# 208 list scatters moved from behind the scores' walk into it, one behind each chunk's four gathers

## The chip, the cores and the metric

The kernel runs on one core of a Trainium2 chip. The metric is the device time of one execution in microseconds (us); before the change it is 8403.33, the median of three runs (8403.28 to 8412.75).

## The reference, cut to what matters

A four-layer graph network on 6250 nodes of 128 features with 106250 directed edges (`src`, `dst`, sorted by `dst`). Each layer normalises the features, transforms them and adds up rows over the edges. The change touches the second layer (attention) and prepares the third (typed convolution):

```python
# second layer, four heads
e = leaky_relu(a_src[src] + a_dst[dst], 0.2)          # the scores
e_exp = exp(e - segment_max(e, dst)[dst])
alpha = e_exp / (segment_sum(e_exp, dst)[dst] + 1e-16)
out = segment_sum(xw[src] * alpha, dst) + bias
x = x + lif_25_steps(out) + h
# third layer, t = edge type: one sum by dst, one sum by src
aggA = segment_sum(x[src] * m_t, dst)
aggB = segment_sum(x[dst] * m_t, src)
```

The sum by `src` needs the edges in order of `src`. The kernel sorts them itself: it works out a place for each edge and writes the pair (key, source) to that place of a list in HBM. These writes are the scatters of the change.

## The kernel before, in words

The edges stand in 832 tiles of 128, one edge per partition; 4 tiles are a chunk, so there are 208 chunks. A ring of 4 chunk buffers (`GATHERED`) takes the rows that GpSimd (POOL) fetches from a table in HBM, one indirect DMA for each tile. Each engine has its own program, and semaphores join them. The order of POOL's program is fixed by hand in `@block.gpsimd`:

- `walk("l0", ...)`, the first layer's 832 gathers;
- `scatter(range(EARLY))`, the first 96 of the 832 scatters into `list_dram` (L612), after a wait for the places;
- `walk("g1", ...)`, **the scores' walk**: 832 gathers of `gat_tab` rows (features and source scores, 528 bytes each; L599). Ahead of a chunk POOL waits until its buffer is free (`wk.free`). VectorE copies the source scores out (L1598), SyncE (SP) writes the chunk's rows on to `gat_rows` (L529), and VectorE hands the buffer back once that has landed (`kept`, L1601);
- `scatter(range(EARLY, MIDDLE))`, 336 scatters;
- a wait for the end of the attention sums (`walks["gb"].added`), then `scatter(range(MIDDLE, NT))`, the last 400;
- `walk("l2", ...)` over `typed_tab` once that is stored, then three more walks.

A scatter writes 8 bytes for each of 128 edges. Ahead of each sixteenth tile POOL waits for the batch of sixteen two batches back (`listed`). The whole list is read back by SP (L554) before the second sum of the third layer.

Beside the scores' walk ScalarE and TensorE spread the destination scores over the edges (L977 to L992, L762), paced by VectorE. When the walk is over, VectorE and TensorE find the maximum of each segment, and then the **attention sums** begin (`aggregate("gb", ...)`): SP brings the kept chunks back from `gat_rows` (L544), ScalarE exponentiates (L1015), VectorE weighs (L1657), makes the one-hot matrices (L1281) and adds (L1303), and TensorE multiplies (L710). POOL has no gathers in that stage. After it follow the 25 spiking steps, with the typed tables made beside them (stored by SP, L550).

Of the kernel before, what the change touches and what calls it, by code (L numbers as in the profile page):

```python
# [58 lines left out]
def program(nc, x, src, dst, etype, weight, w0, b0, w1, att_src, att_dst, b1,  # L59
# [15 lines left out]
    NCH = NT // CT  # L75
# [6 lines left out]
    XW = D + HEADS  # L82
# [12 lines left out]
    assert NB <= BUCKETS - 2  # L95
    BATCH = 16
    EARLY = 6 * BATCH
    MIDDLE = EARLY + 21 * BATCH
    assert NT % (2 * BATCH) == 0
    NBP = NB + 1  # L100
    NP3 = 3
# [1 line left out]
    def dram(name, shape, dt=F32):  # L103
        return nc.dram_tensor(name, shape, dt, kind="Internal").ap()
# [3 lines left out]
    gat_tab = dram("gat_tab", (NB * P, XW))  # L108
# [8 lines left out]
    with ctx:  # L117
        def sb(name, shape, dt=F32):
            return ctx.enter_context(nc.sbuf_tensor(name, shape, dt))
# [36 lines left out]
        SRCI = sb("SRCI", [P, NT], I32)  # L156
# [415 lines left out]
        @block.gpsimd  # L572
        def _(pool):
            pool.memset(ONE[:, :], 1.0).then_inc(s_const, 1)
            pool.memset(IDENT[:, :], 0.0).then_inc(s_const, 1)
            pool.memset(LOWER[:, :], 1.0).then_inc(s_const, 1)
            pool.iota(IOTA[:, :], pattern=[[1, NBP * P]], base=0, channel_multiplier=0,
                      allow_small_or_imprecise_dtypes=True).then_inc(s_const, 1)
            pool.iota(PB[:, :], pattern=[[P, NBP]], base=0, channel_multiplier=1,
                      allow_small_or_imprecise_dtypes=True).then_inc(s_const, 1)  # L580
            pool.wait_ge(s_const, 3)
            pool.affine_select(out=IDENT[:, :], in_=IDENT[:, :], compare_op=ALU.not_equal, fill=1.0,
                               base=0, pattern=[[-1, P]], channel_multiplier=1).then_inc(s_const, 1)

            pool.affine_select(out=LOWER[:, :], in_=LOWER[:, :], compare_op=ALU.is_gt, fill=0.0,
                               base=0, pattern=[[-1, P]], channel_multiplier=1).then_inc(s_const, 1)
            pool.iota(KCOL[:, :], pattern=[[1, BUCKETS]], base=0, channel_multiplier=0,
                      allow_small_or_imprecise_dtypes=True).then_inc(s_const, 1)
            pool.iota(CHUNK_AT[:, :], pattern=[[1, 1]], base=0, channel_multiplier=CE,
                      allow_small_or_imprecise_dtypes=True).then_inc(s_const, 1)  # L590

            def walk(name, table, width, rows):

                wk = walks[name]
                for c in range(NCH):
                    u = c % RING
                    pool.wait_ge(wk.free, c + 1)
                    for t in range(CT):
                        pool.indirect_dma_start(out=G3[:, u * CT + t, 0:width], out_offset=None, in_=table,  # L599
                                                in_offset=bass.IndirectOffsetOnAxis(  # L600
                                                    ap=rows[:, c * CT + t:c * CT + t + 1], axis=0),
                                                ).then_inc(wk.gathered[u], 16)

            pool.wait_ge(s_stored, 16)
            walk("l0", row_tabs[0], D, SRCI)
            def scatter(tiles):

                for t in tiles:
                    turn, k = divmod(t // BATCH, 2)
                    if t % BATCH == 0 and turn:  # L610
                        pool.wait_ge(listed[k], turn * (16 * BATCH))
                    pool.indirect_dma_start(out=list_dram,  # L612
                                            out_offset=bass.IndirectOffsetOnAxis(ap=PLACE[:, t:t + 1], axis=0),
                                            in_=REC[:, 2 * t:2 * t + 2], in_offset=None).then_inc(listed[k], 16)

            pool.wait_ge(placed, 1)
            scatter(range(EARLY))
            pool.wait_ge(s_stored, 16 * (NG + 1))
            walk("g1", gat_tab, XW, SRCI)
            scatter(range(EARLY, MIDDLE))  # L620
            pool.wait_ge(walks["gb"].added, NCH + 2)
            scatter(range(MIDDLE, NT))

            for k in range(SLOTS):
                pool.wait_ge(typed_stored[k], 16 * len(range(k, NB, SLOTS)))
            walk("l2", typed_tab, D, KEYI)
            pool.wait_ge(nb_stored, 16 * (NB + 1))
            walk("l2b", typed_b_tab, D, PLACE)
            pool.wait_ge(s_stored, 16 * (2 * NG + 1))
            walk("l3a", row_tabs[1], D, SRCI)  # L630
            pool.wait_ge(s_stored, 16 * (3 * NG + 1))
            walk("l3b", row_tabs[2], D, SRCI)
# [1160 lines left out]
```

## Time and profile before

| | |
|---|---|
| time, median of three runs | 8403.33 us |
| the profiled execution: time, span | 8408.54 us, 8406.8 us |
| busy share: PE, PEld, DVE, ACT, POOL | 42%, 35%, 38%, 13%, 70% |
| chain that ended last, shares | POOL 30%, PE 22%, issue 21%, DVE 13%, DMA 7% |
| granted TensorE clock, mean | 0.546 |

The span is the time from the first to the last instruction; PE is TensorE's matmuls, PEld its weight loads, DVE VectorE, ACT ScalarE, POOL GpSimd, SP SyncE. An indirect DMA on POOL is busy while POOL makes it up, not until its data land. "issue" is time in which an engine waited for nothing that the profile shows. In span time the scores' walk runs from 1554.8 to 2593.4, the attention sums from about 2660 to 3340.9, and the third layer's first walk from 3950.9.

### The profile page before, as it was taken

The numbers are of one execution on the slowest core, as the hardware profiler recorded it, in microseconds if no ns is written. First come the engines' busy times: TensorE is split into PE (matmuls) and PEld (weight loads), VectorE is DVE, ScalarE is ACT, GpSimd is POOL, SyncE is SP. The second block draws the span as 40 slices with busy tenths as digits, with TensorE's granted clock in tenths as the row PEclk, the third lists the DMA queues.
The fourth block names the chain that finished last, engine by engine and source line by source line (L and its number), as shares of the span: only waits on it lengthen the run. The fifth ranks groups of instructions, "written<-read, shape, count | busy, mean of one in ns | idle before, by whom it ended". The sixth has DMA issues, their size and how long they took to land.

```text
span 8406.8 us, 91850 instructions
## 1 busy us (share of the span) xinstructions
PE 3558.5 (42%) x14814; PEld 2930.8 (35%) x14815; DVE 3209.3 (38%) x6992; ACT 1118.0 (13%) x1899; POOL 5856.3 (70%) x5837
## 2 busy tenths in 40 slices
PE   1354443100003665442555554444445545454443
PEld 1344332100002565111444444444444444344442
DVE  4434566300004556993222222222243333433335
ACT  1000001333331111772000000000010000100001
POOL 0577777777777740787777777777757777477774
PEclk7555555555555666565555555555555555555555
DMA  1212111455553322001222221111122222122221
GB/s 39 53 51 50 44 45 32 98 135 134 135 134 80 84 82 71 19 27 34 64 65 64 63 58 51 51 51 51 51 53 52 53 52 52 48 52 52 53 52 47
DMA packets 335300, 521.81 MB, mean 62 GB/s; under 512 B 121172, under 2 KB 187560, under 8 KB 335200
## 3 DMA queue, kind: packets, MB, share of 16 engines
q0 software_dynamic: 186368, 330.08, 16.8%
q1 hardware_dynamic: 148831, 190.78, 7.5%
q14 instruction: 85, 0.69, 0.0%
q8 instruction: 16, 0.26, 0.0%
HBM read 421.31 MB, written 99.13 MB: 62 GB/s over the span
## 4 chain that ended last, share of the span: by engine, by line
POOL 30%; PE 22%; issue 21%; DVE 13%; DMA 7%; DVEq 6%; ACT 1%; SPq 1%; ACTq 0%; POOLq 0%
POOL GATHERED L599 23%; PE PS L710 21%; POOL list_dram L612 7%; DMA GATHERED<-gat_tab,SRCI 3%; DVE OH L1287 3%; DVE OH L1281 2%; DVEq L307 2%; DMA gat_rows<-GATHERED 2%; DVE EX L1487 1%; DVE T L1092 1%; DVE SM L1102 1%; DMA GATHERED<-row_tab,SRCI 1%; DVEq L312 1%; DVEq L1303 1%; DMA GATHERED<-typed_tab,KEYF 1%
## 5 line engine op out<-in xcount | busy, mean ns | idle before, releaser
L710 PE MATMUL PS<-GATHERED,OH 128*128 128x128 f32 (+1 forms) x10240 | 2594.9, 435 | 2894.6 <-issue 1012.1
L710 PEld LDWEIGHTS PS<-GATHERED,OH 128*128 128x128 f32 x10240 | 2256.2, 324 | 3289.6 <-issue 1462.0
L599 POOL DMA_INDIRECT GATHERED<-row_tab,SRCI x2496 | 2462.6, 987 | 1159.4 <-issue 736.3
L612 POOL DMA_INDIRECT list_dram<-REC,PLACE x832 | 968.2, 1164 | 537.3 <-DVE ACC L1303 276.4
L599 POOL DMA_INDIRECT GATHERED<-typed_b_tab,PLACE x832 | 822.5, 989 | 261.8 <-issue 236.5
L599 POOL DMA_INDIRECT GATHERED<-typed_tab,KEYF x832 | 811.0, 975 | 253.6 <-issue 238.6
L599 POOL DMA_INDIRECT GATHERED<-gat_tab,SRCI x832 | 785.0, 944 | 253.6 <-issue 203.3
L1287 DVE TENSOR_SCALAR OH<-IOTA,DSTF,WF 128x128 f32 x2048 | 583.7, 360 | 378.8 <-issue 350.2
L1303 DVE TENSOR_TENSOR X<-X,PS 128x128 f32 x512 | 147.4, 288 | 1386.5 <-PE PS L710 1386.3
L710 PE MATMUL PS<-T,OH 128*128 128x132 f32 x2048 | 446.6, 396 | 246.8 <-DVE OH L1281 92.5
L1303 DVE TENSOR_TENSOR T<-T,PS 128x128 f32 x512 | 146.9, 287 | 1016.5 <-PE PS L710 1015.1
L710 PEld LDWEIGHTS PS<-T,OH 128*128 128x128 f32 x2048 | 402.1, 292 | 291.3 <-DVE OH L1281 192.4
L762 PE MATMUL PS<-AMP,EQ 128*128 x832 | 56.4, 177 | 968.2 <-DVE EX L1574 952.6
L1303 DVE TENSOR_TENSOR ACC<-ACC,PS 128x129 f32 (+1 forms) x512 | 148.2, 289 | 637.1 <-PE PS L710 635.6
L1281 DVE TENSOR_TENSOR OH<-IOTA,DSTF 128x512 f32 (+1 forms) x512 | 355.7, 695 | 90.4 <-issue 81.8
L762 PEld LDWEIGHTS PS<-AMP,EQ 128*128 128x128 bf16 x832 | 38.3, 107 | 986.4 <-issue 986.4
L903 ACT ACTIVATE H<-T,DINV 128x128 f32<-128x128 f32 x98 | 29.9, 394 | 2103.3 <-DVEq L56 2103.3
L1574 DVE TENSOR_REDUCE EX<-PS 128x48 f32 x208 | 43.2, 208 | 684.7 <-issue 684.7
L841 PE MATMUL PS<-ACC,WSB 128*128 128x448 bf16 x350 | 146.1, 518 | 282.2 <-ACT ACC L1020 282.2
L1281 DVE TENSOR_TENSOR OH<-IOTA,REC 128x512 f32 (+1 forms) x256 | 178.1, 696 | 185.4 <-issue 183.2
L1281 DVE TENSOR_TENSOR OH<-IOTA,SM 128x512 f32 (+1 forms) x256 | 177.7, 694 | 175.6 <-issue 172.8
L977 ACT ACTIVATE SCR<-ROWI,SM 128x512 bf16<-128x512 int16 x208 | 150.0, 721 | 632.7 <-DMA ROWI<-dst_rows 629.1
(263 smaller groups left out, 3071.0 us busy)
## 6 DMA issues: line engine op xcount, KB each, us to landing
gat_rows<-GATHERED SPq DMA_DIRECT2D x208, 264.0 KB, 2.2
GATHERED<-gat_rows SPq DMA_DIRECT2D x208, 264.0 KB
GATHERED<-row_tab,SRCI POOLq DMA_INDIRECT x2496, 2.5
ROWI<-dst_rows SPq DMA_DIRECT2D x208, 128.0 KB, 3.6
list_dram<-REC,PLACE POOLq DMA_INDIRECT x832
GATHERED<-gat_tab,SRCI POOLq DMA_INDIRECT x832
GATHERED<-typed_tab,KEYF POOLq DMA_INDIRECT x832, 2.5
GATHERED<-typed_b_tab,PLACE POOLq DMA_INDIRECT x832, 2.5
```

Of the source, the lines that this page charges most:

```text
L307: eng.load(regs[p], table[0:1, bass.ds(c * REGS, REGS)])
L312: return [eng.snap(r, min_val=0, max_val=b) for r, b in zip(counts[p] + regs[p][2:], names)]
L599: pool.indirect_dma_start(out=G3[:, u * CT + t, 0:width], out_offset=None, in_=table, in_offset=bass.IndirectOffsetOnAxis(ap=rows[:, c * C ...
L612: pool.indirect_dma_start(out=list_dram, out_offset=bass.IndirectOffsetOnAxis(ap=PLACE[:, t:t + 1], axis=0), in_=REC[:, 2 * t:2 * t + 2], ...
L710: last = mm(bank(p)[:, 0:r.shape[1]], onehot(p, t), r, start=(t == 0), stop=(t == CT - 1))
L762: last = mm(bank(k)[:, t * AW:(t + 1) * AW], onehots_[:, t * P:(t + 1) * P], AMP[:, bass.ds(b * AW, AW)], start=True, stop=True)
L841: last = mm(SPIKES[:, k, :], IDB, SPK[t % 2][:, k * (GB * D // 2):(k + 1) * (GB * D // 2)], start=(t == 0), stop=(t == LIF_T - 1))
L977: nc.scalar.activation(SCRB[:, CE:2 * CE], ROWI[:, u * CE:(u + 1) * CE], ACT.Abs, bias=NODE[:, bass.ds(first, 1)], scale=float(FAR)).then_ ...
L1092: step(v.tensor_tensor(o, a, b, op))
L1281: return v.tensor_tensor(onehot(p, 0, CT).rearrange("p (t w) -> p t w", t=CT), IOTA[:, bass.ds(b * P, P)].rearrange("p (o w) -> p o w", o= ...
L1287: last = v.tensor_scalar(onehot(p, t), IOTA[:, bass.ds(b * P, P)], DSTF[:, bass.ds(c * CT + t, 1)], weights[:, bass.ds(c * CT + t, 1)], AL ...
L1303: return v.tensor_tensor(dest, dest, bank(p)[:, 0:F], ALU.add)
```

## The change

One scatter goes behind the four gathers of each chunk of the scores' walk, 208 in all. The scatters behind the walk fall from 336 to 128; `MIDDLE` stays 432 (96 + 208 + 128), so the last 400 are the same ones at the same place. The order of the tiles is unchanged, and so are the waits for each batch.

```diff
-    MIDDLE = EARLY + 21 * BATCH
+    BESIDE = EARLY + NCH
+    MIDDLE = BESIDE + 8 * BATCH
...
-            def walk(name, table, width, rows):
+            def walk(name, table, width, rows, beside=None):
                 for c in range(NCH):
...
+                    if beside:
+                        beside(c)
...
-            walk("g1", gat_tab, XW, SRCI)
-            scatter(range(EARLY, MIDDLE))
+            walk("g1", gat_tab, XW, SRCI, lambda c: scatter([EARLY + c]))
+            scatter(range(BESIDE, MIDDLE))
```

## Rows read from the trace of the kernel before

**Rows 1.** Page, part 4: chain that ended last, shares of the span by line.
```profile
POOL GATHERED L599 23%; PE PS L710 21%; POOL list_dram L612 7%; DMA GATHERED<-gat_tab,SRCI 3%; DVE OH L1287 3%; DVE OH L1281 2%; DVEq L307 2%; DMA gat_rows<-GATHERED 2%; DVE EX L1487 1%; DVE T L1092 1%; DVE SM L1102 1%; DMA GATHERED<-row_ta
```

**Rows 2.** Page, costliest groups: line, engine, count, busy, mean ns, idle before.
```profile
L612 POOL DMA_INDIRECT list_dram<-REC,PLACE x832 | 968.2, 1164 | 537.3 <-DVE ACC L1303 276.4
L599 POOL DMA_INDIRECT GATHERED<-gat_tab,SRCI x832 | 785.0, 944 | 253.6 <-issue 203.3
```

**Rows 3.** Timeline of POOL around the scores' walk: start, us, instruction, idle before.
```profile
1553.52 0.96 POOL L612 DMA_INDIRECT list_dram<-REC,PLACE  x1 [0.30 <-issue]
1554.79 0.99 POOL L599 DMA_INDIRECT GATHERED<-gat_tab,SRCI  x1 [0.30 <-issue]
1556.09 0.96 POOL L599 DMA_INDIRECT GATHERED<-gat_tab,SRCI  x1 [0.31 <-issue]
1557.35 0.94 POOL L599 DMA_INDIRECT GATHERED<-gat_tab,SRCI  x1 [0.30 <-issue]
...
2592.18 0.94 POOL L599 DMA_INDIRECT GATHERED<-gat_tab,SRCI  x1 [0.30 <-issue]
2593.43 1.00 POOL L612 DMA_INDIRECT list_dram<-REC,PLACE  x1 [0.30 <-issue]
2594.73 0.98 POOL L612 DMA_INDIRECT list_dram<-REC,PLACE  x1 [0.30 <-issue]
```

**Rows 4.** Groups by line and shape, 1560 to 2590, inside the scores' walk.
```profile
L599 POOL DMA_INDIRECT GATHERED<-gat_tab,SRCI x826 | 779.3, 943 | 251.8 <-issue 201.5 <-DVEq L1601 50.3
L1598 DVE COPY T<-GATHERED 128x16 f32 x207 | 37.3, 180 | 243.3 <-DMA GATHERED<-gat_tab,SRCI 239.6 <-issue 3.7
```

**Rows 5.** Chain of waits, 1556 to 1600: start, us, what.
```profile
1593.56 3.59 DMA GATHERED<-gat_tab,SRCI
1597.34 2.16 DMA gat_rows<-GATHERED
1599.80 0.94 POOL GATHERED L599
```

**Rows 6.** Timeline of POOL, end of the attention sums.
```profile
3063.55 0.97 POOL L612 DMA_INDIRECT list_dram<-REC,PLACE  x1 [0.30 <-issue]
3340.92 0.97 POOL L612 DMA_INDIRECT list_dram<-REC,PLACE  x1 [276.41 <-DVE ACC L1303]
```

**Rows 7.** Timeline of POOL, from the last scatters to the third layer's walk.
```profile
3949.59 0.96 POOL L612 DMA_INDIRECT list_dram<-REC,PLACE  x1 [0.30 <-issue]
3950.86 0.99 POOL L599 DMA_INDIRECT GATHERED<-typed_tab,KEYF  x1 [0.30 <-issue]
3952.16 0.96 POOL L599 DMA_INDIRECT GATHERED<-typed_tab,KEYF  x1 [0.31 <-issue]
```

**Rows 8.** Timeline of SP, 3650 to 4000: the last stores of the typed table.
```profile
3668.29 187.72 SPq L550 DMA_DIRECT2D typed_tab<-GATHERED  x28
```

**Rows 9.** Timeline, early scatters: one beside a long VectorE instruction, then thirteen.
```profile
1437.70 6.69 DVE L1099 SCALAR_TENSOR_TENSOR T<-ACC,SM 128x6272 f32<-128x6272 f32 x1
1438.70 6.54 POOL L612 DMA_INDIRECT list_dram<-REC,PLACE  x1 [0.30 <-issue]
1445.54 0.96 POOL L612 DMA_INDIRECT list_dram<-REC,PLACE  x1 [0.30 <-issue]
...
1460.83 0.97 POOL L612 DMA_INDIRECT list_dram<-REC,PLACE  x1 [0.31 <-issue]
```

**Rows 10.** Groups by line and shape, 2700 to 3060: attention sums, scatters beside them.
```profile
L612 POOL DMA_INDIRECT list_dram<-REC,PLACE x261 | 279.1, 1069 | 82.3 <-issue 82.3
L1281 DVE TENSOR_TENSOR OH<-IOTA,DSTF 128x512 f32 x135 | 93.6, 694 | 3.0
L1303 DVE TENSOR_TENSOR ACC<-ACC,PS 128x132 f32 x134 | 38.7, 289 | 116.8 <-PE PS L710 115.9 <-issue 0.4
```

**Rows 11.** The same, 3070 to 3330: attention sums, no scatters.
```profile
L1281 DVE TENSOR_TENSOR OH<-IOTA,DSTF 128x512 f32 x100 | 69.2, 692 | 2.2
L1303 DVE TENSOR_TENSOR ACC<-ACC,PS 128x132 f32 x100 | 28.9, 289 | 77.1 <-PE PS L710 76.5 <-issue 0.2
```

## The prediction

> **What bounds the kernel now.** I read the chain that ended last first. POOL's indirect DMAs lead it: L599, the gathers, 23% of the span, and L612, the scatters, 7% [rows 1]. L612's 7% say that some scatters are on the path, but not which. The groups tell that a gather of the scores' walk keeps POOL for 0.944 us and a scatter for 1.164 us in the mean, and that POOL once sat idle for 276.4 us ahead of a scatter, until VectorE's L1303 was done [rows 2].
>
> Three stretches decide, so next comes POOL's timeline. In the scores' walk the first gather starts at 1554.79, the third at 1557.35, the last (number 832) at 2592.18 [rows 3]. Over the 829 steps from the third on that is 1034.83/829 = 1.248 us from one to the next: 0.944 busy and 0.30 between. The groups inside the walk show no other gap: 251.8 us of idle for 826 gathers is 0.305 each [rows 4]. VectorE, on the other side, waits for the gathers' data (239.6 of 243.3 us ahead of L1598). So POOL's issue is the bound of this stage, 208 chunks of 4 x 1.248 = 4.993 us.
>
> The chain within the walk seems to say otherwise: a gather of 1593.56 that takes 3.59 us to land, the store of its chunk's rows (1597.34, 2.16 us), and then POOL at 1599.80 [rows 5]; these landings are the 3% and 2% of DMA in the whole chain [rows 1]. But the gap ahead of POOL's instruction is no longer there than anywhere. Buffers tell why. The last gather of a chunk starts 3 x 1.25 = 3.74 us after the first, lands 3.59 later, and 2.65 after that (1599.80 - 1597.15) the buffer is back: 9.98 us. Four chunks pass in 19.97, so a buffer is free 10 us before it is wanted, and that event merely fell into one of POOL's 0.30 us gaps.
>
> In the attention sums the scatters stand beside other work. The last of the 336 is issued at 3063.55; then POOL waits until 3340.92 for the end of the sums [rows 6]. They end long before the stage does. Then the 400 scatters run up to 3949.59, and the gathers of the third layer start at 3950.86 with no wait between [rows 7], though SP's last typed store was issued by 3856 (3668.29 + 187.72) [rows 8]. So those 400 are on the path, and the change leaves them where they are.
>
> **What the change removes, adds and moves.**
>
> *Added in the walk.* 208 scatters are issued by the engine that bounds the stage. The one behind the last chunk follows the last gather, so 207 stand ahead of a gather that the scores wait for. An undisturbed scatter takes 1.274 us of POOL's time: from 1445.54 to 1460.83 there are 12 steps, 15.29/12 [rows 9]. That gives 207 x 1.274 = 264 us.
>
> *The switching.* Where gathers follow a scatter the first two took 0.99 and 0.96 us instead of 0.944, at both places that have it without a pause [rows 3, 7], and the first scatter behind gathers 1.00 instead of 0.97 [rows 3]. Start to start these are 1.30 for the scatter (2593.43 to 2594.73), 1.30 and 1.26 for the two gathers (1554.79 to 1557.35). A new chunk is then 1.30 + 1.30 + 1.26 + 2 x 1.248 = 6.356 us, 1.363 more than 4.993, and 207 x 1.363 = 282 us. The trace has no stretch in which the two kinds alternate; the extra could be a first-use cost that goes away. I bound it by 264 (none) and 282 (every time), and take 282, since all the rows at a switch show it.
>
> A scatter could also be dearer. Beside the attention sums it took (279.1 + 82.3)/261 = 1.385 us [rows 10]. A VectorE instruction of 6.69 us held one for 6.54 [rows 9]. In the walk VectorE's work is small (L1598 is 0.18 us), and gathers average 0.943 there [rows 4], so I take the undisturbed price; 207 x (1.385 + 0.089) = 305 us is the upper end. Below nothing is excluded: POOL issues in order and already does nothing else there.
>
> *The waits that move along.* Each sixteenth scatter waits for the batch two back, whose last tile is 17 scatters earlier. Beside the sums the mean gap of 0.315 us (82.3/261), those waits included, is hardly over the 0.30 between any two instructions [rows 10]; in the walk 17 scatters are over 100 us. Cost: nothing. Queued behind it would be the gathers of the next chunk and through them SP's stores, VectorE's copies and the scores.
>
> *The scatters' writes.* They go into the same queue as the gathers. If a gather's landing is later by a few us, the 10 us in hand (15 with the longer chunk: 25.4 - 10) cover it, save behind the last gather, where it is a few us once.
>
> *Removed behind the walk.* From 2593.43 on 128 scatters are left instead of 336. The stretch from the walk's end to the first sums sees the same overlap as before, as more than it holds are left. In the sums VectorE adds 134 times in 360 us with scatters (2.687 us each) and 100 times in 260 without (2.600) [rows 10, 11]. The 208 scatters cover 208 x 1.385 = 288 us; that is 288/2.687 = 107 adds, and 107 x 0.087 = 9 us won. Ends: 0 (the two stretches add up different edges, so the difference may be theirs) and 18, twice the reading. POOL's longer idle time ahead of 3340.92 is worth nothing: L1303 ends that wait, not the scatters [rows 6].
>
> *Sum.* 8408.54 (the profiled execution, 1.74 of it around its span) + 282 - 9 = 8681.5. That execution is 5.2 over the median of the runs, so against the median 8403.33 the forecast is 8676 us, 3.2% slower.
>
> **A rule against the trace.** Beside the sums VectorE's one-hot (L1281, two inputs in SBUF) takes 694 ns with scatters and 692 without [rows 10, 11]; so scatters cost VectorE's instructions next to nothing, while VectorE's 6.69 us did hold a scatter [rows 9]. The Trainium skill ("SBUF — State Buffer", SBUF: two separate sides) calls the port pair that the two engines share an exclusive lock: whoever starts first has it for the whole instruction, and a VectorE instruction with two inputs in SBUF can be the one that waits for a POOL instruction. By that rule taking scatters out of the sums could be worth far more than 9 us; the rows show the lock one way only. It is a rival below.
>
> **The rivals.**
>
> *No extra at a switch.* Then the walk grows by 264: 8403 + 264 - 9 = 8658. For it: alternation within 6 us is not what the rows show, they show a change after long runs. Against: second instructions are late too. 0.31.
>
> *A dearer scatter*, 305 us: 8699. For it: DMA is busier in the walk. Against: the gathers do not stretch there [rows 4]. 0.06.
>
> *Landings become the bound.* The batch waits bound a scatter's landing only by 17 x 1.385 = 23.5 us. If a gather behind one landed that late, a buffer cycle would be 3.85 + 23.5 + 2.65 = 30.0 us, a chunk 7.5 instead of 6.356, and 208 x 1.14 = 238 us more: 8914. It decides from a landing of 25.4 - 3.85 - 2.65 = 18.9 us, against 3.59 now [rows 5]. 0.03. The Trainium skill ("DMA: Bandwidth & Descriptors", Queues, rings and completion order) states that a DMA's count lands only after all earlier writes of that DMA engine, also those of other queues; that speaks for later landings, and no row here has a scatter's.
>
> *The scores' walk has room* (the other side). If POOL in truth waited for buffers, as the chain has it [rows 5], a scatter would fit into the wait ahead of each chunk, and only the 9 us would be left: 8394, not slower. It decides where the gap ahead of a chunk's first gather reaches 1.27 us; the rows have 0.30 [rows 3, 4]. 0.03.
>
> *POOL holds VectorE in the sums* (the lock). If each of the 208 had blocked VectorE for its 0.97 us, 202 us would come back in place of 9: 8676 - 193 = 8483. Against: 694 and 692 ns. 0.01.
>
> **How the numbers follow.** The forecast itself has 0.56, so 8676 is predicted. The range is 8640 to 8706: from 8658 less 18 for unlike executions to 8699 plus 7; it holds the forecast, the free switch and the dearer scatter, 0.93 together. A measurement of this kernel tells about 0.2%, 17 us, from no change. 8394 is within that: 0.03 for the same, of which I give 0.01 to faster. All other cases are slower: 0.97.
>
> **What would show it.** In the new profile POOL is solid through the walk, with steps of 6.27 to 6.36 us by chunk and 0.30 gaps; the walk takes about 1320 us instead of 1037; scatters within it stay near 0.97 to 1.00 us. The sums follow some 282 us later and are shorter by some 9; POOL's idle ahead of the last 400 grows to about 276 + 279 us (208 scatters fewer by 1.385 us, less the 9); and the stretch from the last 400 on has the old length. The forecast is wrong if gaps ahead of chunks grow (landings), if chunks stay at 4.99 us (room), or if the sums shrink by more than 20 us.

## The result and the profile after

The changed kernel takes 8680.96 us, the median of 8 runs (8674.78 to 8699.85), against 8413.15 for the kernel before, timed beside it (8403.28 to 8420.47). The ratio is 1.0323, with a 95% interval of 1.0312 to 1.0335: slower by 3.2%. The profiled execution took 8674.93 us with a span of 8673.1, 266.3 over the span before.

The forecast was 8676 us, the range 8640 to 8706. The mechanism was the one named. Two terms of the sum were wrong in size, and one of them was no effect of the change at all; the experiments were needed to see that.

First POOL's timeline in the middle of the scores' walk (start, us, instruction, idle before), where before only gathers stood [rows 3]:

```profile
2400.64 0.99 POOL L615 DMA_INDIRECT list_dram<-REC,PLACE  x1 [0.30 <-issue]
2401.93 0.97 POOL L600 DMA_INDIRECT GATHERED<-gat_tab,SRCI  x1 [0.30 <-issue]
2403.20 0.94 POOL L600 DMA_INDIRECT GATHERED<-gat_tab,SRCI  x1 [0.30 <-issue]
2404.45 0.94 POOL L600 DMA_INDIRECT GATHERED<-gat_tab,SRCI  x1 [0.31 <-issue]
2405.70 0.94 POOL L600 DMA_INDIRECT GATHERED<-gat_tab,SRCI  x1 [0.30 <-issue]
2406.95 0.99 POOL L615 DMA_INDIRECT list_dram<-REC,PLACE  x1 [0.30 <-issue]
...
2866.50 0.94 POOL L600 DMA_INDIRECT GATHERED<-gat_tab,SRCI  x1 [0.30 <-issue]
```

A chunk takes 2406.95 - 2400.64 = 6.31 us instead of 4.993. The gaps are 0.30 us as before: POOL still waits for nothing. A scatter is 0.99 busy, the first gather behind it 0.97, the second 0.94. The walk began at 1556.17, so from first to last gather it takes 1310.3 us, 272.9 more than the 1037.4 of before.

The groups inside the walk, 1560 to 2860, answer [rows 4]: idle is 0.305 us for each of POOL's instructions of either kind, and what has grown is VectorE's wait for the gathered rows, from 243.3 to 547.6 us.

```profile
L600 POOL DMA_INDIRECT GATHERED<-gat_tab,SRCI x824 | 782.9, 950 | 251.2 <-issue 251.2
L615 POOL DMA_INDIRECT list_dram<-REC,PLACE x206 | 203.4, 987 | 62.8 <-issue 62.8
L1601 DVE COPY T<-GATHERED 128x16 f32 x206 | 36.1, 175 | 547.6 <-DMA GATHERED<-gat_tab,SRCI 547.6
```

Then the shares of the chain that ended last, against [rows 1]:

```profile
POOL GATHERED L600 26%; PE PS L713 20%; POOL list_dram L615 9%; DVE OH L1290 2%; DVE OH L1284 2%; DVEq L308 2%; DVE EX L1490 1%; DVE T L1095 1%; DVE SM L1105 1%; DMA GATHERED<-typed_tab,KEYF 1%; DVEq L313 1%; DMA GATHERED<-row_tab,SRCI 1%; 
```

The scatters went from 7% to 9%: 9% of 8673 less 7% of 8407 is some 190 us. The gathers went from 23% to 26%, some 320 us, but that is not all lengthening: the landings of `gat_tab` rows and of `gat_rows`, 3% and 2% before, are gone from the chain, and gathers stand in their place, though the walk is as it was but for the scatters. In the chain of waits from 1590 to 1600 (start, us, what) no landing stands between POOL's instructions, as one did in [rows 5]:

```profile
1594.09 0.97 POOL GATHERED L600
1595.06 0.31 issue
1595.37 0.94 POOL GATHERED L600
1596.31 0.30 issue
1596.62 0.94 POOL GATHERED L600
1597.56 0.30 issue
1597.87 0.94 POOL GATHERED L600
1598.81 0.30 issue
1599.11 0.99 POOL list_dram L615
```

With another period the buffers come back at other moments, no longer in one of POOL's 0.30 us gaps. That is what the prediction said of the chain's claim: the landing had been put down as POOL's releaser by coincidence. The grouped run below bears it out: between its groups the chunks have the old period, VectorE's hand-back of a buffer (L1604 there) is again named ahead of 83 gathers, and the gap ahead of them is 25.3/83 = 0.305 us, as ahead of all others.

Last, POOL at the end of the attention sums, against [rows 6]:

```profile
3048.76 0.97 POOL L615 DMA_INDIRECT list_dram<-REC,PLACE  x1 [0.30 <-issue]
3050.03 1.13 POOL L615 DMA_INDIRECT list_dram<-REC,PLACE  x1 [0.30 <-issue]
3609.59 0.97 POOL L615 DMA_INDIRECT list_dram<-REC,PLACE  x1 [558.43 <-DVE ACC L1306]
```

The 208 scatters that are gone from here have left POOL idle for 558.4 us instead of 276.4. VectorE's last sum still ends that wait, so nothing is won by it. The last 400 scatters and all that follow have the old length: from the end of the sums to the third layer's first gather 611.1 us, 609.9 before.

### The profile page after: what moved, and what is told of

Read it like the earlier page. It is cut to its first block, busy times and chain, and to the rows that moved or that the text cites. A ratio compares the mean times of both kernels' runs of the same rounds, so it can differ in the third digit from the quotient of the medians.

```text
span 8673.1 us, 91850 instructions
## 1 busy us (share of the span) xinstructions
PE 3548.2 (41%) x14814; PEld 2917.4 (34%) x14815; DVE 3208.5 (37%) x6992; ACT 1117.8 (13%) x1899; POOL 5844.5 (67%) x5837
## 4 chain that ended last, share of the span: by engine, by line
POOL 35%; issue 21%; PE 21%; DVE 13%; DVEq 6%; DMA 3%; ACT 1%; SPq 0%; ACTq 0%; POOLq 0%
POOL GATHERED L600 26%; PE PS L713 20%; POOL list_dram L615 9%; DVE OH L1290 2%; DVE OH L1284 2%; DVEq L308 2%; DVE EX L1490 1%; DVE T L1095 1%; DVE SM L1105 1%; DMA GATHERED<-typed_tab,KEYF 1%; DVEq L313 1%; DMA GATHERED<-row_tab,SRCI 1%; DVEq L1306 1%; DVE T L1306 1%; DVE EX L1493 1%
## 5 line engine op out<-in xcount | busy, mean ns | idle before, releaser
L615 POOL DMA_INDIRECT list_dram<-REC,PLACE x832 | 954.5, 1147 | 815.2 <-DVE ACC L1306 558.4
```

Source lines behind the costliest of these rows:

```text
L615: pool.indirect_dma_start(out=list_dram, out_offset=bass.IndirectOffsetOnAxis(ap=PLACE[:, t:t + 1], axis=0), in_=REC[:, 2 * t:2 * t + 2], ...
```

## The experiments

What is compared is mostly the length of two stretches in the profile: the walk (first to last gather of `gat_tab`) and the sums' stretch (last gather to the end of the attention sums, where POOL's wait ends). In the kernel before they are 1037.4 and 748.7 us (2592.18 - 1554.79, 3340.92 - 2592.18), in the changed one 1310.3 and 743.1.

### Sixteen in a row

```diff
-lambda c: scatter([EARLY + c])
+lambda c: scatter(range(EARLY + c, EARLY + c + 16)) if c % 16 == 0 else None
```

> The changed kernel with the same 208 scatters in the walk, but sixteen in a row behind every sixteenth chunk (13 places, all ahead of the last gather) in place of one behind each. Theory (POOL's issue bounds the walk; a scatter is 1.275 us, and a switch of kind costs some 0.045 us in each of 208 places): the walk from first to last gather is 1037.4 + 208 x 1.275 + 13 x 0.09 = 1304 us, against 1310.3 with one behind each chunk; the rest is as there, so some 6 us less in all, 1.031 of before. Rival (a scatter hides where a chunk waits for its buffer, or costs by its writes delaying the gathers behind it): sixteen at once leave 20 us in which all four buffers come free, so the walk would gain or lose tens of us, and gaps would stand ahead of gathers.

Measured: the walk takes 1303.5 us, 6.9 less than with one behind each chunk, and the longest gap ahead of any of POOL's instructions in it is 0.32 us. The time is 8686.13 us (1.0329 of before, 1.0312 to 1.0347): no gain is to be seen in the whole. Its profiled execution is 8.4 us longer than the changed kernel's, although the walk is 6.9 shorter: the sums' stretch is 6.3 longer (749.4 against 743.1; see the repeats below), and the stretch behind the sums 8.6 longer (619.7 against 611.1), in which one scatter was held for 12 us (last section). POOL's timeline at one of the 13 places:

```profile
2061.58 0.95 POOL L600 DMA_INDIRECT GATHERED<-gat_tab,SRCI  x1 [0.30 <-issue]
2062.83 1.00 POOL L615 DMA_INDIRECT list_dram<-REC,PLACE  x1 [0.30 <-issue]
2064.13 0.98 POOL L615 DMA_INDIRECT list_dram<-REC,PLACE  x1 [0.30 <-issue]
2065.42 0.96 POOL L615 DMA_INDIRECT list_dram<-REC,PLACE  x1 [0.30 <-issue]
...
2081.95 0.97 POOL L615 DMA_INDIRECT list_dram<-REC,PLACE  x1 [0.30 <-issue]
2083.22 0.99 POOL L600 DMA_INDIRECT GATHERED<-gat_tab,SRCI  x1 [0.30 <-issue]
2084.51 0.96 POOL L600 DMA_INDIRECT GATHERED<-gat_tab,SRCI  x1 [0.30 <-issue]
2085.78 0.94 POOL L600 DMA_INDIRECT GATHERED<-gat_tab,SRCI  x1 [0.30 <-issue]
```

Two things follow. There is no room for a scatter anywhere in the walk, and no delay of the gathers behind it for which POOL would wait: 208 x 1.275 and the 13 switches give the length, wherever the scatters stand. And the price of a switch depends on what went before. After a run of sixteen scatters the second gather is still late (0.96), as it was in the rows of before; with one scatter in every chunk it is not (0.94), and the first has 0.97 instead of 0.99. So the extra is 1.320 - 1.275 = 0.045 us a chunk there, half of the 0.089 read at the ends of long runs.

### Half, and all

Behind every second chunk one (104, and 232 behind the walk); and all 336 in the walk, one or two behind each chunk.

```diff
-lambda c: scatter([EARLY + c])
+lambda c: scatter([EARLY + c // 2]) if c % 2 else None
```

> Half the change: a scatter behind every second chunk (104, of which 103 ahead of the last gather), the other 232 behind the walk. Theory (a fixed price for each scatter that POOL issues): walk 1037.4 + 103 x 1.32 = 1173 us; the attention sums win half of the 5.6 us; in all some 133 us over before, 1.016. Rival (room of some size in each chunk): less than half of the change's price, near nothing if the room is over 0.6 us a chunk.

```diff
-lambda c: scatter([EARLY + c])
+lambda c: scatter(range(EARLY + c * 336 // NCH, EARLY + (c + 1) * 336 // NCH))
```

> All 336 scatters in the walk, one or two behind each chunk, none behind it. Theory: 207 places at 1.32 us and some 127 seconds at 1.275 ahead of the last gather: walk 1037.4 + 273 + 162 = 1472 us; the attention sums run beside no scatter and win some 9 us against before; in all 426 us over before, 1.051. Rival (landings become the bound as more scatters stand in the queue): a chunk longer than its issue, with gaps over 0.30 us ahead of first gathers, and over 450 us in all.

Measured, one execution each: 8552.94 us with half and 8874.33 with all, beside 8409.53 for the kernel before. The walks are 1173.0 and 1481.0 us. With half the walk is as expected to the decimal: 135.6 us for 103 scatters, 1.317 each, against 272.9 for 207, 1.318 each. With all it is 443.6 for 334, 1.328 each, 9 us over the expectation, since a second scatter in a row costs a little (0.98 busy) and makes the switch back dearer again. So the price is the scatters' number times a nearly constant 1.32 us, and no gap in either walk is over 0.32 us.

The whole times are 143.4 and 464.8 us over before, more than the 133 and 426 expected, and the second is over the 450 that the rival of the late landings had named. But that excess is not in the walk, where the rival has it. In the profiled executions the sums' stretch is 0.8 us shorter with half and 10.0 longer with all than before, and the stretch behind the sums is 8.2 and 8.7 longer, with one held scatter in each (last section).

The gathers did not land later either. VectorE's copy of a chunk's scores waits for all four gathers of the chunk, so the time from the start of the last gather to the start of that copy is an upper bound of its landing. In the changed kernel, for the gather at 2405.70 shown above:

```profile
2408.48 0.17 DVE L1601 COPY T<-GATHERED 128x16 f32 x1 [2.96 <-DMA GATHERED<-gat_tab,SRCI]
```

That is 2.78 us, against 3.59 in [rows 5]. Over the 208 chunks the median is 3.56 us before, 2.73 after and 2.72 with all 336, and the longest 4.54, 3.96 and 3.92. The rival of the late landings falls by that: the prediction has it decide from 18.9.

The sums' stretch refutes the expectation: 747.9 us with half and 758.7 with none beside it, where the theory had some 739 for none. See below.

### A memset in place of the scatter

The scatters as before; in the walk, behind each chunk:

```diff
+def spare(c):
+    pool.wait_ge(s_spare, c)
+    pool.memset(SPARE[:, :], 0.0).then_inc(s_spare, 1)
...
+walk("g1", gat_tab, XW, SRCI, spare)
+scatter(range(EARLY, MIDDLE))
```

> The scatters as in the kernel before (336 behind the walk); in the walk a memset of 128x1024 floats on GpSimd behind each chunk's four gathers, which issues no DMA and touches nothing that is used. Theory (what counts is POOL's time): the memset holds POOL some 0.9 to 1.3 us (128x128 took 0.21), and the walk grows by 207 times its step, some 190 to 270 us; the attention sums as before. Rival (the scatters' writes in the gathers' queue are what costs): the walk stays near 1037 us and the time near before.

Measured: 8587.07 us in one execution, 177.5 over the kernel before. POOL's timeline in the walk:

```profile
2399.23 0.94 POOL L602 DMA_INDIRECT GATHERED<-gat_tab,SRCI  x1 [0.30 <-issue]
2400.18 0.96 POOL L626 MEMSET SPARE<- 128x1024 f32 x1
2401.31 0.95 POOL L602 DMA_INDIRECT GATHERED<-gat_tab,SRCI  x1 [0.17 <-issue]
...
2405.06 0.94 POOL L602 DMA_INDIRECT GATHERED<-gat_tab,SRCI  x1 [0.30 <-issue]
```

The memset is busy 0.96 us, but it follows the gather at once, and the next gather comes 0.17 behind it: a chunk is 2405.06 - 2399.23 = 5.83 us, 0.84 more than 4.993, and 207 x 0.84 = 174. The walk's 1209.7 us are 172.3 over, 0.832 a chunk; the sums' stretch, 755.3, makes up about the rest. I had counted a gap of 0.30 around it, so the expected 190 to 270 was too much; that the walk grows by its step, with no DMA at all, is what the experiment was for. POOL's time is the price, not the scatters' writes.

### No scatter beside the sums

```diff
-    MIDDLE = EARLY + 21 * BATCH
+    MIDDLE = EARLY
```

> The kernel before with its 336 scatters moved the other way, behind the attention sums (736 there, none in the walk and none beside the sums). Theory: the walk stays at 1037.4 us; from the last gather to the end of the sums it is 748.7 less some 9 us, which is all that scatters beside the sums cost; the 336 stand on the path behind the sums at 1.274 us each, 428 us, so the third layer's walk starts some 419 us later and the time is near 8830. Rival (POOL's scatters hold VectorE in the sums): the sums shorten by 100 us or more.

Measured: 8844.44 us in one execution; the walk is 1037.5 us. The sums' stretch is 750.8 us, 2 longer than with 336 scatters beside it, not 9 shorter. Behind the sums the 736 scatters take 1043.1 us up to the third layer's first gather, against 609.9 for 400: 433 us for the 336, 1.29 each. That is near the expected 428.

The windows of [rows 10, 11] can be laid on this trace as they are, since its sums begin within 0.3 us of those of before. First 2700 to 3060, now without scatters:

```profile
L1281 DVE TENSOR_TENSOR OH<-IOTA,DSTF 128x512 f32 x134 | 92.7, 692 | 2.8
L1303 DVE TENSOR_TENSOR ACC<-ACC,PS 128x132 f32 x134 | 38.7, 289 | 117.3 <-PE PS L710 116.5 <-issue 0.6
```

Then 3070 to 3330:

```profile
L1303 DVE TENSOR_TENSOR ACC<-ACC,PS 128x132 f32 x99 | 28.6, 289 | 81.3 <-PE PS L710 81.1
```

VectorE adds 134 times in the first window, exactly as with 261 scatters beside it. The first part is the slower one without scatters too, so the term of 9 us in the prediction is no gain from fewer scatters. What then makes this stretch 743, 749, 751 or 759 us long?

### The same kernels once more

Four of these kernels were profiled a second time, unchanged.

> The kernel before, profiled once more. Disputed is what sets the length from the walk's last gather to the end of the attention sums: 748.7 us with 336 scatters beside them, 743.1 with 128, but 758.7 and 750.8 with none. Theory A (TensorE's granted clock, which falls out otherwise in each execution, sets it): a second execution of the same kernel gives another length, anywhere from 743 to 759. Theory B (a property of the kernel, scatters included): 748.7 again, within 2 us. The walk is 1037.4 us by both.

> The changed kernel, profiled once more. Theory A: the stretch from the last gather to the end of the sums is not 743.1 again, but somewhere between 743 and 759. Theory B: 743.1 again, within 2 us. The walk is 1310.3 us by both.

> The kernel with no scatters in the walk or beside the sums, profiled once more. Theory A: the stretch comes out other than 750.8, between 743 and 759. Theory B: 750.8 again, within 2 us.

> The kernel with all 336 scatters in the walk, profiled once more. Theory A: the stretch comes out other than 758.7, between 743 and 759, and longer where the granted clock is lower. Theory B: 758.7 again, within 2 us. The walk is 1481.0 us by both.

Measured (8409.25, 8676.39, 8840.36 and 8859.99 us); the sums' stretch in us, by kernel:

| scatters beside the sums | first profile | second profile |
|---|---|---|
| 336 (the kernel before) | 748.7 | 741.9 |
| 128 (the changed kernel) | 743.1 | 741.9 |
| 0 (736 behind the sums) | 750.8 | 743.7 |
| 0 (all 336 in the walk) | 758.7 | 744.1 |

The stretch does not repeat, and it does not go with the number of scatters; the walk repeats within 1.3 us (1038.4, 1311.6, 1038.4, 1482.0). Three of the four stretches moved by 6.8 to 14.6 us, which speaks for theory A, though two second profiles lie at 741.9, under its 743; the changed kernel alone came back within the 2 us of theory B. But the second profiles were all taken on one chip, and not on those of the first profiles of the last two kernels, so the difference between first and second can belong to the chip as well as to the execution. On that one chip the four stretches lie within 2.2 us, and those with 336 and with 128 scatters beside the sums are the same to 0.1 us. Busy time by engine shows where it sits. From the first sums to their end, kernel with all 336 in the walk, first profile (stretch, us, then busy us of PE, PEld, DVE, ACT, POOL, the granted clock, DMA share, GB/s):

```profile
3108.00:3795.90 687.90, 454.87 (x2048) 409.63 (x2048) 385.16 (x720) 109.40 (x255) 0.00 (x0) 0.63 0.30 81
```

The same kernel, second profile:

```profile
3110.00:3783.50 673.50, 436.30 (x2048) 391.97 (x2048) 385.11 (x720) 109.42 (x255) 0.00 (x0) 0.67 0.30 83
```

The kernel before, first profile:

```profile
2663.00:3340.90 677.90, 446.56 (x2048) 402.07 (x2048) 385.73 (x720) 109.40 (x255) 310.35 (x291) 0.65 0.30 83
```

The kernel before, second profile:

```profile
2669.00:3340.50 671.50, 434.19 (x2048) 390.86 (x2048) 385.03 (x720) 109.41 (x255) 310.64 (x291) 0.67 0.32 84
```

VectorE is busy for 385 us in all four. TensorE takes 434 to 455 us for the same 2048 matmuls, and the stretch is long where the granted clock is low: 0.63 with 687.9 us, 0.65 with 677.9, 0.67 with 673.5 and 671.5. This holds for all nine kernels' first profiles too (0.63 to 0.66, the longest stretch again the one with 0.63). At the same clock of 0.65 the sums' stretch is 748.7 us with 336 scatters beside it, 749.4 with 128 (the grouped run) and 750.8 with none. The clock goes between its two levels, 1.2 and 2.4 GHz, and its mean over the sums is not the same in all executions. The two parts of one trace whose rates of adds the prediction compared [rows 10, 11] differ in it as well: 0.63 from 2700 to 3060, 0.68 from 3070 to 3330. No run sets the clock by itself, so that it sets the length is read from executions side by side, and what makes it differ, the execution or the chip, is not settled.

### More scatters beside the sums

The other experiments point the other way: POOL has idle time beside the sums [rows 6], the last 400 scatters are on the path [rows 7], and the typed tables leave some 95 us [rows 7, 8]. So, from the kernel before:

```diff
-    MIDDLE = EARLY + 21 * BATCH
+    MIDDLE = EARLY + 26 * BATCH
```

> The kernel before with 80 of the last 400 scatters moved ahead, into the 276 us in which POOL idles beside the attention sums (416 behind the walk, 320 after the sums). Theory: beside the sums a scatter costs some 0.03 us, 2 us in all; the third layer's walk then starts when both the 320 scatters (about 3845) and the typed tables (last store issued about 3856) are done, near 3862 instead of 3951: 89 us less, about 8320, 0.989 of before. Rival (the typed tables come later with POOL's scatters out of their way, or the sums pay 0.3 us a scatter): under 65 us won.

and with `33 * BATCH`:

> The same with 192 moved (528 behind the walk, 208 after the sums), which just fills POOL's idle time. Theory: the sums pay some 5 us; the scatters after them end near 3660, so the typed tables set the start of the third layer's walk, near 3865: about 86 us less than before and no better than with 80. Rival (POOL's scatters slow the spiking steps): the typed tables are ready earlier and more than 95 us are won.

Measured: 8316.80 us (0.9892 of before, 0.9876 to 0.9909) and 8321.23 us (0.9892, 0.9876 to 0.9909), both beside 8413.77. Either beats both kernels, by the 1.1% that was expected. The sums' stretch is 753.5 us with 416 scatters beside it and 753.9 with 528, against 750.8 with none on the same chip: some 3 us at most for 528 scatters, where 5 were expected. POOL's timeline at the start of the third layer, with 80 moved:

```profile
3863.86 0.96 POOL L612 DMA_INDIRECT list_dram<-REC,PLACE  x1 [0.30 <-issue]
3865.13 0.97 POOL L612 DMA_INDIRECT list_dram<-REC,PLACE  x1 [0.30 <-issue]
3866.40 0.99 POOL L599 DMA_INDIRECT GATHERED<-typed_tab,KEYF  x1 [0.30 <-issue]
```

And with 192:

```profile
3687.47 1.30 POOL L612 DMA_INDIRECT list_dram<-REC,PLACE  x1 [0.30 <-issue]
3865.95 0.98 POOL L599 DMA_INDIRECT GATHERED<-typed_tab,KEYF  x1 [177.18 <-DMA typed_tab<-GATHERED]
```

With 80 the scatters end just behind the typed tables and still set the start; with 192 POOL waits 177.2 us for the tables, and the start is the same to 0.5 us. That is the new bound. Both starts are 84 to 85 us earlier than before; the rest of the 97.0 and 92.5 us won lies behind them, where the work is the same and executions differ by some us. SP's last typed stores with 192 moved, against [rows 8]:

```profile
3607.02 256.76 SPq L550 DMA_DIRECT2D typed_tab<-GATHERED  x35
```

The last was issued by 3863.78, 515.0 us behind the end of the sums (3348.77); before, with 400 scatters beside the spiking steps in place of 208, it was 515.1 (3856.01 - 3340.92). So POOL's scatters don't slow the spiking steps that make the tables.

## Why the prediction was right, and where it was not

- **POOL's issue bounds the walk, and a scatter there costs its whole issue:** shown. Half, one, all, grouped, and a memset each lengthen the walk by POOL's own time, and no gap in a walk with scatters is over 0.32 us.
- **The scatter's price, 1.274 us:** shown by the grouped run, whose walk is 208 x 1.275 and 13 switches over that of before, within 1 us.
- **The switching, 0.089 us a chunk:** too large. It was read at the ends of long runs; in alternation it is 0.045. The walk grew by 273 us, not 282, halfway between the forecast and the rival with no extra at all (264).
- **The sums shorter by 9 us:** wrong. The step was to put a difference between two parts of one execution down to the scatters, though the clock differed between them as well (0.63 and 0.68). Without any scatters the first part has the same 134 adds in 360 us. The first pair of profiles even seemed to bear the term out (748.7 and 743.1), but the second pair has 741.9 twice. In the second profiles, all on one chip, the stretch is no shorter without scatters either (743.7 and 744.1).
- **The two misses cancelled, which is luck.** 282 - 9 made 273, and the walk alone is 272.9. The medians differ by 267.8, the interval is about 262 to 282, the rest being what executions differ by. The kernel before, too, was 8413.15 this time and not the 8403.33 from which the forecast counts.
- **The idle time ahead of the last 400 scatters, 276 + 279:** 558.4 us measured, worth nothing.
- **The chain's landings:** coincidence, as read from the 0.30 us gaps; they left the chain when the period changed.
- **The rivals.** Room in the walk falls by the walks' linear growth. Landings as a bound fall by the landings: 4.54 us at the longest before, 3.96 after, where 18.9 was needed. (In that rival's sum the first three gathers of a chunk were put at 3.85 us; the prediction's own steps give 1.30 + 1.26 + 1.25 = 3.81, which changes nothing.) A dearer scatter falls: 0.987 us in the walk. That POOL holds VectorE falls too: in the same window L1281 takes 694 ns beside scatters and 692 with none, and sums with none beside them are no shorter.
- **The Trainium skill's two rules.** By the exclusive lock that the Trainium skill states ("SBUF — State Buffer", SBUF: two separate sides) the sums could have gained from fewer scatters; no run shows it. By the ordering of a count behind all earlier writes that the Trainium skill states ("DMA: Bandwidth & Descriptors", Queues, rings and completion order) a gather behind a scatter could land later; by the times to VectorE's copy (2.73 us in the median, 3.56 before) it did not.

## What to carry to other kernels

An instruction is hidden only on an engine that has idle time in that very stage: here the same 208 issues cost 1.32 us each beside one stage and at most a few us in all beside the next. Moving work earlier is worth something only if what stands behind it on the path gets shorter, so look for the stretch in which those instructions themselves end the wait (the last 400 here) and for idle time of their engine ahead of it. And before a rate read from two parts of one trace goes into a sum, compare the granted clock of the two, or the same stretch of a second execution.

## What the runs showed of the hardware that was not expected

A scatter can be held for long by VectorE work that has no long instruction in it. In the spiking steps VectorE runs one 0.6 us instruction behind the other. Scatters go along with them at 1.30 us each, but in the grouped run one that started out of step took 12.03 us:

```profile
3944.03 1.31 POOL L615 DMA_INDIRECT list_dram<-REC,PLACE  x1 [0.30 <-issue]
3946.69 12.03 POOL L615 DMA_INDIRECT list_dram<-REC,PLACE  x1 [1.36 <-issue]
3959.02 0.97 POOL L615 DMA_INDIRECT list_dram<-REC,PLACE  x1 [0.30 <-issue]
```

VectorE's last two instructions of that run were these:

```profile
3956.73 1.15 DVE L1735 SCALAR_TENSOR_TENSOR ACC<-ACC 128x448 f32<-128x448 f32 x2
```

The scatter ended at 3958.72, 0.84 us behind them (3957.88). Ahead of it stands a gap of 1.36 us, by which it had fallen out of step; whether that is the cause is open, as two other scatters of this run behind gaps of 1.71 and 1.72 us took only 1.20 and 0.97. Other runs have one such instruction too (12.04 us with half, 13.63 and 14.68 with all 336), and in them the stretch behind the sums is 618 to 620 us, against 610 to 611 where there is none. With 80 and 192 scatters moved beside the sums there are shorter ones (7.58 and 10.94, and 8.01 us). VectorE's own instructions were no longer for it. What decides whether a scatter gets its turn between two VectorE instructions is open.
